# Another load order and re-searched step lists in a four-stage attention and graph kernel

**Profile.** One profiled execution on the slowest core, in us unless ns is written; L12 is line 12 of the kernel. 1 busy time (PEld: TensorE's weight loads), 2 busy tenths in 40 slices (PEclk: granted clock), 3 DMA queues, 4 the chain that ended last, 5 costly groups with the idle time before them and its releaser, 6 DMA issues.

```text
span 381.4 us, 6561 instructions
## 1 busy us (share of the span) xinstructions
PE 370.9 (97%) x2396; PEld 308.4 (81%) x2396; DVE 280.9 (74%) x427; ACT 181.5 (48%) x308; POOL 131.7 (35%) x125
## 2 busy tenths in 40 slices
...
GB/s 201 333 382 94 2 84 166 89 2 152 65 5 232 90 0 113 103 0 3 0 3 0 2 0 2 0 2 1 2 0 2 0 2 0 3 0 2 0 112 110
DMA packets 25057, 22.47 MB, mean 59 GB/s; under 512 B 9538, under 2 KB 20547, under 8 KB 25027
## 3 DMA queue, kind: packets, MB, share of 16 engines
...
HBM read 12.35 MB, written 3.15 MB: 41 GB/s over the span
## 4 chain that ended last, share of the span: by engine, by line
PE 83%; DMA 5%; SPq 5%; DVE 3%; issue 2%; ACT 1%; ACTq 0%; DVEq 0%
PE slot L564 81%; SPq L496 3%; DMA wk<-in_WkT 3%; DMA q_stack<-q_hi 2%; DMA q_stack<-shiftT 1%; SPq L525 1%; SPq L448 1%; DVE shift L1255 1%; PE slot L693 1%; PE slot L684 0%; PE slot L725 0%; DVE x L1238 0%; ACT q_hi L922 0%; PE slot L742 0%; DVE scratch L1239 0%
## 5 line engine op out<-in xcount | busy, mean ns | idle before, releaser
L1065 POOL TENSOR_TENSOR p_lo<-p_full,p_hi 128x512 fp32r<-128x512 f32 x64 | 90.3, 1422 | 146.6 <-ACT p_hi L1016 146.6
L1016 ACT ACTIVATE p_hi<-p_full 128x512 fp32r<-128x512 f32 x64 | 39.9, 630 | 63.5 <-DVE p_full L1321 63.2
L564 PE MATMUL slot<-adj,u_lo 128*128 128x512 f32 x256 | 69.6, 397 | 0.0
L564 PE MATMUL slot<-adj,u_hi 128*128 128x512 f32 x256 | 69.1, 394 | 0.0
L1331 DVE SCALAR_TENSOR_TENSOR points<-slot,points 128x512 f32<-128x512 f32 x64 | 43.7, 687 | 30.5 <-PE slot L564 30.1
L564 PE MATMUL slot<-fs_hi,p_hi 128*128 128x256 f32 x256 | 64.2, 284 | 1.7 <-issue 1.0
L1326 DVE TENSOR_TENSOR u_lo<-slot,u_hi 128x512 fp32r<-128x512 f32 x64 | 43.2, 685 | 28.1 <-ACT u_hi L1026 27.6
L564 PE MATMUL slot<-fs_lo,p_hi 128*128 128x256 f32 x256 | 63.8, 282 | 0.0
L1321 DVE SCALAR_TENSOR_TENSOR p_full<-points 128x512 f32<-128x512 f32 x64 | 60.5, 961 | 3.1
L1026 ACT ACTIVATE u_hi<-slot 128x512 fp32r<-128x512 f32 x64 | 37.7, 597 | 51.4 <-PE slot L564 51.3
L564 PEld LDWEIGHTS slot<-adj,u_lo 128*128 128x128 f32 x256 | 45.4, 189 | 9.5 <-issue 2.2
...
## 6 DMA issues: line engine op xcount, KB each, us to landing
...
```

The lines of the kernel that those rows point to most:

```text
L564: return pe.matmul(dst, lhsT, rhs, start=start, stop=stop, skip_group_check=True)
L1016: act.activation(p_hi[b][:, (i % 2) * H:(i % 2 + 1) * H], p_full[:, p_buf[b, i]], ACT.Copy)\
L1065: pool.tensor_tensor(lo[:, cut], full[:, cut], hi[:, cut].bitcast(F32), ALU.subtract)\
```

**Starting point.**

| what | value |
| --- | --- |
| time, median of 3 runs | 384.51 us (384.05 to 385.11) |
| span of the profiled execution | 381.4 us |
| TensorE busy | 370.9 us, 97% |
| VectorE busy | 280.9 us, 74% |
| ScalarE busy | 181.5 us, 48% |
| GpSimd busy | 131.7 us, 35% |
| granted TensorE clock | 1.00 in every stretch |
| HBM read | 12.35 MB |

**Computes.**

```python
# L0: low-rank update
w = softmax(einsum('bsh,nh->bsn', x, router_W) + router_b)
a_sum = einsum('bsh,arh->bsr', x, lora_A)              # lora_A is the context
y = einsum('bsr,nhr->bsnh', a_sum, lora_B)
x = nan_to_num(x + 0.5 * einsum('bsn,bsnh->bsh', w, y))
# L1: cross attention and layer norm
Q, K, Vv = x @ Wq.T + bq, ctx @ Wk.T + bk, ctx @ Wv.T + bv   # 32 heads of 16
attn = softmax(where(mask, Q @ K / 4, -inf))
x = layer_norm(x + (attn @ Vv) @ Wo.T + bo) * ln_g + ln_b
# L2, L3: the same twice; idx = the 8 nearest columns of the context by distance
for i in range(4):
    p = where(x >= 0, x, 0.01 * x)
    c = w_center[i] @ p
    gn = w_neighbor[i] @ group(p, idx)                 # summed over the 8 neighbours
    x = (c + gn.sum(neighbours)) / 9 + x
```

**Change tried.** The load order is another: `wk` and `xyz1` go ahead of `loraB`. All five lists are written anew: the same steps, in another order, with other PSUM banks, and other buffers for `lk`. No operation, shape or number of steps is changed. The opening of each list and one piece of the graph part are shown.

```diff
-LOADS = "xyz0 ctxT x0 loraB wk xyz1 x1 small wq wv wo"
+LOADS = "xyz0 ctxT x0 wk xyz1 loraB x1 small wq wv wo"
...
 PE_STEPS = """
-mb:0 dist0_0:1 dist0_1:2 dist0_2:3 lora0:4 dist0_3:5 router0:4 keys:6,7 lora1:0 mixed0:1,3 values:4,5 adjT0:2,3
-router1:0 dist1_0:6 ua0:1,7 dist1_1:6 mixed1:0,2 ub0 dist1_2:3 uc0 dist1_3:6 ua1:0,1 qa0:2,7 ub1 qb0 uc1 sc0_0:4,5
-qc0 lora2:6 sc0_1:0,1 adjT1:2,3 sc0_2:4,5 router2:0 sc0_3:6,7 dist2_0:1 qa1:2,3 dist2_1:6 shift0:7 dist2_2:4
...
-gb3_5 ga0_6:2,5 gc3_5 gb0_6 gd3_5 gc0_6 wa2_6:3,0,1 gd0_6 wb2_6 wa3_6:1,2,0 wc2_6 wb3_6 wd2_6 wc3_6 ga2_6:3,4 wd3_6
...
+mb0:7 dist0_0:3 dist0_1:4 lora0:6 dist0_2:5 dist0_3:2 router0:0 keys:6,7 lora1:1 mixed0:0,2 router1:1 values:4,5
+dist1_0:6 mixed1:3,1 adjT0:4,5 ua0:2,0 ub0 dist1_1:4 uc0 ua1:3,5 dist1_2:6 dist1_3:7 qa0:0,2 qb0 ub1 sc0_0:6,7 qc0
+uc1 sc0_1:0,1 adjT1:6,7 lora2:3 dist2_0:0 sc0_2:4,5 dist2_1:1 sc0_3:6,7 qa1:2,3 qb1 router2:5 dist2_2:7 lora3:4
...
+gb3_5 gc3_5 gd3_5 ga0_6:5,3 gb0_6 gc0_6 gd0_6 wa2_6:4,6,0 wb2_6 wc2_6 wd2_6 wa3_6:7,1,1 wb3_6 wc3_6 ga2_6:5,0 gb2_6
...
 ACT_STEPS = """
-sq0 lbh low0 rE0 sq1 wqh kh kb0 mh0_1 low1 woh mh0_0 adjC0 rE1 vb0 mh1_0 mh1_1 xh0_0 xb0_0 xh0_1 xb0_1 qh0_0 qf0_0
...
+sq0 low0 sq1 rE0 kh low1 lbh mh0_1 rE1 wqh kb0 mh0_0 adjC0 mh1_0 xh0_0 mh1_1 xb0_0 xh0_1 vb0 woh qh0_0 qf0_0 xb0_1
...
 DVE_STEPS = """
-init mr fa a_ready fm rA0 rB0 near0_0 near0_3 near0_2 near0_1 kl mk ml0_1 vr ml0_0 rA1 near1_0 rB1 near1_1 ml1_0
...
+mr fa init a_ready fm near0_1 rA0 near0_0 near0_2 near0_3 rB0 rA1 mk ml0_1 kl rB1 vr ml0_0 near1_0 ml1_0 raw0_0
...
 POOL_STEPS = """
-zk zb lbl zr wql wol diag0 ql0_0 ql0_1 diag1 ql1_0 ql1_1 ql2_0 ql2_1 pl0_1 pl0_0 ql3_1 ql3_0 pl1_0 pl1_1 pl0_2 pl0_3
...
+zb zr lbl zk diag0 wql ql0_0 ql0_1 ql1_0 ql1_1 diag1 wol ql2_0 ql2_1 pl0_1 pl0_0 ql3_0 ql3_1 pl1_0 pl1_1 pl0_3 pl0_2
...
 SP_STEPS = """
-kst ks0 ld_x2 ld_xyz2 qsh0 ld_x3 ld_xyz3 sd0 qs0 qsh1 ks1 qs1 sd1 ld_fs qsh2 sd2 ks2 qs2 qsh3 sd3 ks3 qs3
+kst ld_xyz2 ks0 ld_x2 qsh0 ld_x3 qs0 sd0 qsh1 ld_xyz3 ks1 sd1 qs1 ld_fs qsh2 qs2 ks2 sd2 sd3 ks3 qsh3 qs3
```

More of the change, by code:

```diff
@@ L40 @@
 POOL_LN = ()
-LOADS = "xyz0 ctxT x0 loraB wk xyz1 x1 small wq wv wo"
+LOADS = "xyz0 ctxT x0 wk xyz1 loraB x1 small wq wv wo"
 PE_STEPS = """
-mb:0 dist0_0:1 dist0_1:2 dist0_2:3 lora0:4 dist0_3:5 router0:4 keys:6,7 lora1:0 mixed0:1,3 values:4,5 adjT0:2,3
-router1:0 dist1_0:6 ua0:1,7 dist1_1:6 mixed1:0,2 ub0 dist1_2:3 uc0 dist1_3:6 ua1:0,1 qa0:2,7 ub1 qb0 uc1 sc0_0:4,5
-qc0 lora2:6 sc0_1:0,1 adjT1:2,3 sc0_2:4,5 router2:0 sc0_3:6,7 dist2_0:1 qa1:2,3 dist2_1:6 shift0:7 dist2_2:4
-dist2_3:5 lora3:6 mixed2:0,7 qb1 router3:5 qc1 sc1_0:6,7 ua2:0,4 w0_0:2,3 sc1_1:6,7 ub2 w0_1:2,3 uc2 at0_0:0,1,5
@@ L52 @@
[L52 to L66, removed]
@@ L67 @@
-wc1_6 gd3_3 wd1_6 ga1_6:4,2 wa2_4:3,6,1 gb1_6 wb2_4 gc1_6 wc2_4 gd1_6 wd2_4 wa3_4:7,0,0 ga2_4:1,4 wb3_4 gb2_4 wc3_4
-gc2_4 wd3_4 ga3_4:5,6 gd2_4 gb3_4 wa0_5:7,0,1 gc3_4 wb0_5 gd3_4 wc0_5 wa2_5:1,2,0 wd0_5 wb2_5 ga0_5:3,6 wc2_5 gb0_5
-wd2_5 ga2_5:0,7 gc0_5 gb2_5 gd0_5 gc2_5 wa3_5:1,2,1 gd2_5 wb3_5 wa0_6:0,3,0 wc3_5 wb0_6 wd3_5 wc0_6 ga3_5:1,4 wd0_6
-gb3_5 ga0_6:2,5 gc3_5 gb0_6 gd3_5 gc0_6 wa2_6:3,0,1 gd0_6 wb2_6 wa3_6:1,2,0 wc2_6 wb3_6 wd2_6 wc3_6 ga2_6:3,4 wd3_6
-gb2_6 ga3_6:0,5 gc2_6 gb3_6 gd2_6 gc3_6 wa0_7:1,2,1 gd3_6 wb0_7 wa2_7:0,3,0 wc0_7 wb2_7 wd0_7 wc2_7 ga0_7:1,4 wd2_7
@@ L72 @@
-gb0_7 ga2_7:2,5 gc0_7 gb2_7 gd0_7 gc2_7 wa3_7:3,0,1 gd2_7 wb3_7 wa1_7:1,2,0 wc3_7 wb1_7 wd3_7 wc1_7 ga3_7:3,4 wd1_7
-gb3_7 ga1_7:0,5 gc3_7 gb1_7 gd3_7 gc1_7 gd1_7
+mb0:7 dist0_0:3 dist0_1:4 lora0:6 dist0_2:5 dist0_3:2 router0:0 keys:6,7 lora1:1 mixed0:0,2 router1:1 values:4,5
+dist1_0:6 mixed1:3,1 adjT0:4,5 ua0:2,0 ub0 dist1_1:4 uc0 ua1:3,5 dist1_2:6 dist1_3:7 qa0:0,2 qb0 ub1 sc0_0:6,7 qc0
+uc1 sc0_1:0,1 adjT1:6,7 lora2:3 dist2_0:0 sc0_2:4,5 dist2_1:1 sc0_3:6,7 qa1:2,3 qb1 router2:5 dist2_2:7 lora3:4
@@ new lines @@
+shift0:6 qc1 mixed2:1,2 router3:5 dist2_3:0 sc1_0:6,7 ua2:1,4 sc1_1:6,7 w0_0:2,3 ub2 w0_1:6,7 sc1_2:2,3 uc2 w0_2:6,7
+w0_3:2,3 at0_0:0,1,4 at0_1 at0_2 at0_3 sc1_3:6,7 qa2:3,1 qb2 norm0:4,5 mixed3:6,7 qc2 rows0:4,5 sc2_0:2,3 shift1:0
+oa0 sc2_1:2,3 ob0 oc0 sc2_2:0,1 sc2_3:6,7 ua3:3,2 w1_0:6,7 ub3 w1_1:0,1 w1_2:4,5 uc3 w1_3:6,7 at1_0:0,1,3 at1_1
+shift2:2 at1_2 at1_3 rows1:7,4 qa3:6,5 qb3 norm1:0,1 qc3 wa0_0:3,2,0 wb0_0 wc0_0 wd0_0 sc3_0:0,1 oa1 sc3_1:0,1
+sc3_2:2,3 ob1 w2_0:0,1 oc1 w2_1:2,3 sc3_3:0,1 ga0_0:6,7 w2_2:2,3 at2_0:0,1,5 at2_1 shift3:4 gb0_0 gc0_0 w2_3:2,3
@@ new lines @@
+gd0_0 at2_2 at2_3 wa1_0:4,6,1 wb1_0 wc1_0 wd1_0 rows2:2,7 norm2:0,1 wa0_1:5,3,0 wb0_1 wc0_1 wd0_1 oa2 ob2 oc2
+ga1_0:6,0 ga0_1:1,2 w3_0:4,5 gb1_0 gc1_0 gd1_0 w3_1:4,5 gb0_1 gc0_1 w3_2:6,7 at3_0:4,5,3 at3_1 w3_3:0,1 gd0_1 at3_2
+at3_3 wa1_1:7,6,1 wb1_1 wc1_1 wa0_2:0,1,0 adjT2:4,5 wd1_1 wb0_2 wc0_2 wd0_2 dist3_0:2 dist3_1:7 ga1_1:3,6 gb1_1 gc1_1
+gd1_1 norm3:0,1 ga0_2:3,7 gb0_2 gc0_2 gd0_2 wa2_0:1,6,1 wb2_0 rows3:2,0 wa1_2:3,7,0 wb1_2 wc1_2 wc2_0 wd2_0 oa3 wd1_2
+ob3 ga1_2:1,6 oc3 gb1_2 gc1_2 gd1_2 wa0_3:7,5,0 wb0_3 wc0_3 ga2_0:4,3 dist3_2:6 dist3_3:1 wd0_3 wa1_3:2,0,0 wb1_3
@@ new lines @@
+gb2_0 gc2_0 wc1_3 wd1_3 gd2_0 adjT3:6,7 ga0_3:1,5 gb0_3 gc0_3 gd0_3 wa3_0:3,7,1 wb3_0 ga1_3:4,6 gb1_3 wc3_0 wd3_0
+gc1_3 gd1_3 wa0_4:2,5,0 wb0_4 wc0_4 ga3_0:0,7 wd0_4 gb3_0 gc3_0 gd3_0 wa2_1:1,5,1 wb2_1 wc2_1 wd2_1 ga0_4:4,3 gb0_4
+gc0_4 gd0_4 ga2_1:2,7 gb2_1 gc2_1 gd2_1 wa3_1:4,3,0 wb3_1 wc3_1 wd3_1 wa1_4:2,5,1 wb1_4 wc1_4 ga3_1:0,3 gb3_1 gc3_1
+wd1_4 gd3_1 wa2_2:0,7,0 wb2_2 wc2_2 ga1_4:2,3 wd2_2 gb1_4 gc1_4 gd1_4 wa3_2:6,1,1 wb3_2 wc3_2 wd3_2 ga2_2:7,3 gb2_2
+gc2_2 ga3_2:5,2 gb3_2 gd2_2 gc3_2 gd3_2 wa1_5:6,0,1 wb1_5 wc1_5 wd1_5 wa2_3:5,7,0 wb2_3 wc2_3 wd2_3 ga1_5:1,0 gb1_5
@@ new lines @@
+gc1_5 gd1_5 wa3_3:7,4,1 wb3_3 wc3_3 wd3_3 ga2_3:5,0 gb2_3 gc2_3 gd2_3 wa1_6:1,6,0 wb1_6 wc1_6 wd1_6 ga3_3:2,0 gb3_3
+gc3_3 gd3_3 wa2_4:3,6,1 wb2_4 wc2_4 ga1_6:2,1 gb1_6 gc1_6 wd2_4 gd1_6 wa3_4:3,0,0 wb3_4 wc3_4 wd3_4 ga2_4:4,7 gb2_4
+ga3_4:5,6 gc2_4 gd2_4 gb3_4 wa0_5:2,4,0 wb0_5 gc3_4 wc0_5 wd0_5 gd3_4 wa2_5:7,1,1 wb2_5 wc2_5 wd2_5 wa3_5:4,3,1
+ga0_5:2,5 gb0_5 gc0_5 gd0_5 ga2_5:0,6 gb2_5 wb3_5 wc3_5 gc2_5 wd3_5 gd2_5 wa0_6:5,2,0 wb0_6 wc0_6 ga3_5:0,1 wd0_6
+gb3_5 gc3_5 gd3_5 ga0_6:5,3 gb0_6 gc0_6 gd0_6 wa2_6:4,6,0 wb2_6 wc2_6 wd2_6 wa3_6:7,1,1 wb3_6 wc3_6 ga2_6:5,0 gb2_6
@@ L74 @@
+wd3_6 gc2_6 gd2_6 wa0_7:3,2,0 wb0_7 wc0_7 wd0_7 ga3_6:0,5 gb3_6 ga0_7:6,7 gc3_6 gd3_6 gb0_7 gc0_7 gd0_7 wa2_7:2,3,0
+wb2_7 wc2_7 wd2_7 wa3_7:4,1,1 wb3_7 ga2_7:5,7 gb2_7 wc3_7 wd3_7 gc2_7 gd2_7 wa1_7:3,2,0 wb1_7 wc1_7 wd1_7 ga3_7:6,7
+gb3_7 ga1_7:1,0 gc3_7 gd3_7 gb1_7 gc1_7 gd1_7
 """
 ACT_STEPS = """
-sq0 lbh low0 rE0 sq1 wqh kh kb0 mh0_1 low1 woh mh0_0 adjC0 rE1 vb0 mh1_0 mh1_1 xh0_0 xb0_0 xh0_1 xb0_1 qh0_0 qf0_0
-qh0_1 qf0_1 sq2 xh1_0 low2 adjC1 kb1 xh1_1 rE2 sh0 xb1_1 xb1_0 low3 mh2_0 mh2_1 qh1_0 sq3 rE3 qh1_1 qf1_0 qf1_1
@@ L78 @@
[L78 to L87, removed]
@@ L88 @@
-uh2_14 uh2_15 uh3_14 uh3_15 uh1_14 uh1_15
+sq0 low0 sq1 rE0 kh low1 lbh mh0_1 rE1 wqh kb0 mh0_0 adjC0 mh1_0 xh0_0 mh1_1 xb0_0 xh0_1 vb0 woh qh0_0 qf0_0 xb0_1
+qh0_1 qf0_1 xh1_0 sq2 adjC1 low2 xh1_1 kb1 xb1_0 rE2 qh1_0 qf1_0 sh0 low3 mh2_0 mh2_1 qf1_1 qh1_1 rE3 ex0_0 ex0_1
+xb1_1 ex0_2 ex0_3 xh2_0 ac0_1 xh2_1 ac0_0 kb2 qf2_0 ah0_0 qh2_0 mh3_1 ah0_1 qh2_1 sh1 xb2_1 mh3_0 qf2_1 vb1 xb2_0
+dev0 ex1_0 ex1_1 ex1_2 ex1_3 xh3_0 xh3_1 ac1_1 sq3 ph0_0 ph0_1 fh ac1_0 sh2 kb3 qh3_0 ah1_0 vb2 uh0_0 uh0_1 qf3_0
@@ new lines @@
+qh3_1 ah1_1 xb3_0 qf3_1 ex2_0 ex2_1 dev1 ex2_2 sh3 ph1_0 ph1_1 ex2_3 ph0_2 ac2_0 ac2_1 ph0_3 uh1_1 uh1_0 ah2_0 uh0_2
+uh0_3 ah2_1 ex3_0 vb3 ex3_1 ph1_3 xb3_1 ph1_2 ex3_2 ex3_3 ac3_1 ph0_4 ph0_5 ac3_0 dev2 uh1_3 uh1_2 uh0_5 uh0_4 ph2_1
+ph1_4 ph2_0 ph1_5 ah3_0 ah3_1 uh2_1 uh1_4 ph0_6 ph0_7 uh2_0 uh1_5 adjC2 dev3 uh0_6 ph1_6 ph1_7 uh0_7 ph3_0 adjC3
+ph3_1 uh1_7 uh1_6 ph0_8 ph2_3 ph2_2 ph0_9 uh3_0 uh3_1 uh0_9 uh0_8 uh2_3 uh2_2 ph3_2 ph3_3 ph1_9 ph1_8 uh3_2 uh3_3
+uh1_8 ph2_4 uh1_9 ph2_5 uh2_4 ph3_4 uh2_5 ph3_5 uh3_4 uh3_5 ph1_10 ph1_11 ph2_6 ph0_11 ph2_7 uh1_10 uh1_11 ph3_6
@@ L89 @@
+uh2_6 ph3_7 uh2_7 ph0_10 uh3_7 ph1_13 ph1_12 uh3_6 uh1_12 ph2_8 uh1_13 ph2_9 uh2_8 ph3_9 ph3_8 uh2_9 uh3_8 uh3_9
+ph2_11 ph2_10 uh0_11 uh0_10 ph3_10 uh2_11 ph3_11 uh2_10 ph0_12 ph0_13 ph1_14 uh3_11 uh3_10 uh0_12 ph2_13 uh0_13
+ph2_12 ph3_12 ph0_15 ph3_13 uh2_13 uh2_12 ph0_14 uh3_12 uh3_13 ph2_14 uh0_15 uh0_14 ph2_15 ph3_14 ph1_15 ph3_15
+uh2_14 uh2_15 uh3_15 uh3_14 uh1_15 uh1_14
 """
 DVE_STEPS = """
-init mr fa a_ready fm rA0 rB0 near0_0 near0_3 near0_2 near0_1 kl mk ml0_1 vr ml0_0 rA1 near1_0 rB1 near1_1 ml1_0
@@ L92 @@
[L92 to L106, removed]
@@ L107 @@
-pt3_10 lk3_12:0 pt3_11 lk3_13:1 pt0_12 pt0_13 lk0_14:2 lk0_15:3 ul2_12 ul2_13 ul3_12 ul3_13 pt2_12 lk2_14:0 pt2_13
-lk2_15:1 pt3_12 pt3_13 lk3_14:2 lk3_15:3 ul0_14 ul0_15 ul2_14 ul2_15 pt0_14 pt0_15 pt2_14 pt2_15 ul3_14 ul3_15
-ul1_14 ul1_15 pt3_14 pt3_15 pt1_14 pt1_15
+mr fa init a_ready fm near0_1 rA0 near0_0 near0_2 near0_3 rB0 rA1 mk ml0_1 kl rB1 vr ml0_0 near1_0 ml1_0 raw0_0
+nan0_0 raw0_1 xl0_0 nan0_1 near1_2 xl0_1 ml1_1 near1_1 near1_3 raw1_0 mx0_0 nan1_0 mx0_1 raw1_1 xl1_0 nan1_1 mx0_3
```

(5 more changed lines are left out.)

20 lines of the change are left out of this document (16 added, 4 removed).

**Estimate beforehand.** The prediction took TensorE to bound the kernel and subtracted 0.5 us for the keys and 1.1 us of attention waits from 384.5 us, giving 382.9 us. Its range, 8 times in 10, was 380.4 to 386.2 us.

**After the run.** Change in run time: -1.1%.

The kernel took 379.49 us (median of 4 runs, 378.81 to 380.12) against 384.28 us before (4 runs, 383.33 to 385.11). The ratio, which rests on more executions of the old kernel than these four, is 0.9892, 95% interval 0.986 to 0.9923; 21 executions of the old kernel that were timed with the first experiments have a median of 383.63 us, 4.1 us above the new one. TensorE's clock has a part in this: in 12 of these 21 its mean granted clock was 0.996 or lower, and they took 383.16 to 386.09 us, while the nine at 0.999 or 1.000 have a median of 382.50 us. All four executions of the new kernel were at 0.999 or 1.000, so without the lower clock the gain is 3.0 us. The profiled executions, both at 1.000, differ by 4.0 us (377.4 against 381.4 us).

What follows compares the result with a forecast made beforehand.

Steps and rivals of the forecast that it cites:

- TensorE bounds the kernel: Whole kernel: TensorE sets the time, with no idle time in the graph part, 50.00 of 50.00 us.
- the graph part gains nothing: Graph part: every matmul stays in place and TensorE has no idle time, so nothing can be gained, only lost.
- what an order can give back are the waits: Before the graph part: only TensorE's waits can be recovered, in all 2.9 us idle between 100 and 150 us.
- the keys gain 0.5 us from the load order: Opening: key weights land some 3 us earlier, but TensorE arrives only at about 14.1 us, so 0.5 us is gained.
- the low-rank weights' split can move behind the keys without harm: Opening: ScalarE splits after the keys, low part stands at about 30.4 us, some 3 us before the first update.
- the waits of attention shrink by about 1.1 us net: Attention: of 2.8 us of waits together, some go and others appear, removing about 1.1 us net.
- The named ones: Waits listed before the graph part: stacked shifts 1.1 us, low part of the attention 1.0 us, low graph weights 0.7 us.
- The rival: Attention or graph part: late splits and closed groups cause stalls, time about 386.5 us; slower by over 0.3% given 0.22.
- the base of the sum: Whole kernel: the old kernel's time of 384.5 us, from which the forecast subtracted its gains.

**Why the prediction was wrong.**

The main cause of the measured gain: TensorE did the same matmuls in 3.9 us less of busy time (367.0 against 370.9 us), with idle time unchanged (7.2 against 7.3 us). Of this, 0.4 us lies ahead of the keys (the products of the context with the key weights, which start at 14.6 us before and 14.5 us after) and is chance of the two profiled executions; from the start of the keys on it is 3.6 us (355.0 against 358.6 us). Most of that, 2.3 to 3.0 us, are edges of the attention steps. Their matmuls fill 32 columns of the array and run four side by side; a block of them between full-width matmuls costs 0.26 to 0.33 us at its two edges in the new lists, and the new list has 7 such blocks instead of 16; nine times that is 2.3 to 3.0 us, an estimate. The Trainium skill, TensorEngine Tiling (Array Packing), section Key Properties, states that changing the tiling mode drains TensorE; the traces agree in that the cost sits at the changes and not inside a block, and their 0.3 us is the number. The rest of the pace, 0.6 to 1.3 us, was not isolated.

What shows it. With two blocks added in batch 2 of the new kernel and nothing waiting there, the same matmuls took 9.71 instead of 9.05 us. From the start of the keys on, the new kernel's busy time rose by 1.3 us with four blocks more and by 1.9 us with six more, and by no more than 0.1 us with the load order alone put back, which changes no block. With the attention steps of the old kernel moved together the same figure fell by 1.2 us for six blocks fewer and by 1.7 us for eight (without the 1.7 us that the keys lost there to a lower clock). That is the same direction at 0.2 us a block; part of the difference is that new waits add to busy time, and the rest is open.

The edges alone are not the whole of it. With six blocks fewer the old kernel was slower, 384.5 us, ratio 1.0032, because idle time rose by 2.9 us: the moved steps held up exponentials and VectorE's reciprocal. Pairing all 16 steps in the old lists gave 385.2 us. So the gain needs fewer blocks and, with them, orders on the other engines under which TensorE waits no more than before. That the search of all five lists achieved this is seen in the idle time; which moves on the other engines did it was not tried.

A second, smaller part of the timed gain is the clock. Of 21 executions of the old kernel 12 had a mean granted clock of 0.996 or lower; with them its median is 383.63 us and without them 382.50 us, so about 1.1 of the 4.1 us is this. Of the 29 executions timed with the new lists and their variations none was below 0.999. The load order is not the reason, since the new lists with the old load order show no such execution in six; which move is was not tried.

Point by point.

- That TensorE bounds the kernel: right. It is busy 97% of the span in both, and 1.0 us of edges added in batches 2 and 3 stood in full to the end.
- That the graph part gains nothing, because no matmul is changed: right where it was said, 50.00 of 50.00 us busy in both. The step that failed stands behind it, that what an order can give back are the waits. Order also sets the pace of busy TensorE, by which matmuls stand next to each other. This term, which measured 3.6 us from the keys on, was missing from the sum. It could be read ahead: in the old trace 16 rows of attention steps were each followed by rows that started late.
- That the keys gain 0.5 us from the load order: missed in size. They started 0.14 us earlier (14.45 against 14.59 us), and with the load order alone taken back the span was 0.3 us longer. Nor would an earlier start have paid: in two variations of the new TensorE list the keys started at 14.03 and 13.55 us, and TensorE then waited 0.7 and 1.0 us for the weights of the values, which it started at 24.57 and 24.43 us, against 24.20 us in the old kernel.
- That the low-rank weights' split can move behind the keys without harm: right, GpSimd was done at 30.6 us (forecast 30.4 us), and the first update began at 33.7 us (forecast near 34 us). The price of not moving it was not named: the new load order in the old lists took 388.8 us.
- That the waits of attention shrink by about 1.1 us net: wrong. The named ones went, and as much came back elsewhere, most of it 1.4 us for `x_lo` and 1.3 us for `inv_sums`. From the keys on TensorE's idle time fell from 4.99 to 4.75 us, by 0.2 us.
- The rival, that closed groups of graph steps leave less slack, with two or three stalls of about 1 us in attention or the graph part: in the graph part it did not come, where the one wait was 0.2 us for `p_hi`. Ahead of it stalls of that size did come (1.0 us for `x_lo`, 0.9 us for `inv_sums`), but others of the same size went in exchange.

The forecast's gain of 1.6 us thus had the right sign by luck: its terms, 0.5 and 1.1 us of waits, measured 0.14 and 0.2 us, and the gain came from a term that it did not have. Of the 3.4 us between the forecast of 382.9 us and the measured 379.49 us, 0.9 us is the base of the sum, 384.5 us from three runs where 21 later ones have a median of 383.63 us, and 2.5 us is gain that was not forecast.
